# Attention stacks in DRAM with a row's groups side by side, read in two halves

### Which function is being tuned?

```python
norm = 1.0 / np.sqrt(KEY_DIM)                    # 16 heads, KEY_DIM 8
Q = jnp.einsum('bsd,hdk->hbsk', q, W_query)
K = jnp.einsum('bsd,hdk->hbsk', q, W_key)
V = jnp.einsum('bsd,hdv->hbsv', q, W_val)
scores = norm * jnp.einsum('hbqk,hbnk->hbqn', Q, K)
attn = jax.nn.softmax(scores, axis=-1)
heads = jnp.einsum('hbqn,hbnv->hbqv', attn, V)
out = jnp.einsum('hbqv,hve->bqe', heads, W_out)
...
h = _layernorm(x, axis=-1) * (1 + ca) + sa
x = x + ga * _L0_attn_ref(h, L0_attn_W_query, L0_attn_W_key, L0_attn_W_val, L0_attn_W_out)
```

### What does the change do?

The stacks lie in DRAM as 2 x 96 rows x 4 groups x 256, so that a row's groups are side by side; before, they lay head by head. The weights' columns are permuted to fit, and the dimensions of `kblk` are exchanged. A read takes two groups (2 KB of a row), each half with its own semaphore, so there are ten reads of a sample instead of five; the first wait for half 0 comes before step 0, that for half 1 before step 8. The reads of half 0 wait for the former sample's step 8 of shifted scores, those of half 1 for its last. The projection moves from step 3 to step 2, `high` from 4 to 3, `low` from 5 to 4; the output steps `heads`, `output`, `outputs_transposed` and the copy to `ots` move one or two steps later.

```diff
--- before.py
+++ after.py
@@ -42,10 +42,10 @@
 
 def row_constants():
 
-    rows = np.zeros((P, HG, HB), np.float32)
+    rows = np.zeros((P, HB, HG), np.float32)
     for g, i in itertools.product(range(HG), range(HB)):
         r = M_ROW + (g % 2) * 2 * HB + 2 * i
-        rows[r:r + 2, g, i] = 1.0
+        rows[r:r + 2, i, g] = 1.0
     return np.ascontiguousarray(rows)
 
 
@@ -130,7 +130,7 @@
 
         loads = sems("load", ["w2", "gate", "up0", "up1", "down", "down1", "wo", "weights", "rows", "gates0", "gates1", "gates2"])
         gate_rows = nc.dram_tensor("gate_rows", (4 * B, D), F32, kind="Internal").ap()
-        stacks = nc.dram_tensor("stacks", (2 * H * 3, DK, S), F32, kind="Internal").ap()
+        stacks = nc.dram_tensor("stacks", (2, M_ROW, HG, S), F32, kind="Internal").ap()
 
 
         T["norm"] = {"stats": sb("stats", [P, TB * SB, 6]), "mv": sb("mv", [P, TB * SB, 2]), "veps": sb("veps", [P, 8]),
@@ -140,7 +140,7 @@
                 return held.enter_context(nc.sbuf_tensor("a_" + name, shape, dt))
 
             T["qs"] = [hold(f"qs{i}", [P, HG, S], F32R) for i in range(2)]
-            T["kblk"] = [hold(f"kblk{i}", [P, HG, HB, S], F32R) for i in range(2)]
+            T["kblk"] = [hold(f"kblk{i}", [P, HB, HG, S], F32R) for i in range(2)]
             T["vaug"] = [hold(f"vaug{i}", [P, TB * H * QUAD + QUAD // 2]) for i in range(2)]
             T["nm"] = hold("nm", [P, TB, P])
             prepare(nc, T, A, loads, sems)
@@ -178,6 +178,14 @@
         def by_row(w, a):
 
             return w.rearrange("p (f i a) k -> p a f i k", i=HB, a=2)[:, a]
+
+        def by_digit(w, a):
+
+            return w.rearrange("p (i d f a) -> p a i d f", i=HB, d=DK, a=2)[:, a]
+
+        def by_head(w, a):
+
+            return w.rearrange("p (f i a) d -> p a i d f", i=HB, a=2)[:, a]
 
         sgn = tmp("sgn", [P, 4, B])
         raw = tmp("raw", [P, 4, B])
@@ -242,8 +250,7 @@
                 act.wait_ge(s["wqkv"], 3 * 16)
                 for a in range(2):
                     for j, w in enumerate((wq, wk)):
-                        nc.scalar.activation(by_group(T["wqk_hi"][:, j, :].rearrange("p (h k) -> p h k", k=DK), a), by_row(w[:, :, :], a),
-                                             ACT.Copy).then_inc(s["whi"], 1)
+                        nc.scalar.activation(by_digit(T["wqk_hi"][:, j, :], a), by_head(w[:, :, :], a), ACT.Copy).then_inc(s["whi"], 1)
                 for a in range(2):
                     nc.scalar.activation(by_group(T["wv"][:, :, :], a), by_row(wv[:, :, :], a), ACT.Copy).then_inc(s["whi"], 1)
 
@@ -255,15 +262,15 @@
                 for i in range(2):
                     nc.vector.memset(T["qs"][i][M_ROW:P, :, :].bitcast(F32), 0.0).then_inc(s["blocks"], 1)
                 dve.wait_ge(s["rows"], 16)
-                nc.vector.tensor_copy(T["kblk"][0][M_ROW:P, :, :, :], T["rows"][M_ROW:P, :, :].unsqueeze(3).to_broadcast([P - M_ROW, HG, HB, S])
+                nc.vector.tensor_copy(T["kblk"][0][M_ROW:P, :, :, :], T["rows"][M_ROW:P, :, :].unsqueeze(3).to_broadcast([P - M_ROW, HB, HG, S])
                                       ).then_inc(s["blocks"], 1)
                 dve.wait_ge(s["ct_ps"], 1)
                 nc.vector.tensor_copy(ct[:, :, :], ps[0][:, 0:2 * B]).then_inc(s["ct"], 1)
                 dve.wait_ge(s["whi"], 4)
                 for a in range(2):
                     for j, w in enumerate((wq, wk)):
-                        hi, lo = (by_group(T[name][:, j, :].rearrange("p (h k) -> p h k", k=DK), a) for name in ("wqk_hi", "wqk_lo"))
-                        nc.vector.tensor_tensor(lo, by_row(w[:, :, :], a), hi.bitcast(F32), ALU.subtract).then_inc(s["wlo"], 1)
+                        hi, lo = (by_digit(T[name][:, j, :], a) for name in ("wqk_hi", "wqk_lo"))
+                        nc.vector.tensor_tensor(lo, by_head(w[:, :, :], a), hi.bitcast(F32), ALU.subtract).then_inc(s["wlo"], 1)
                 dve.wait_ge(s["x"], 16)
                 norm_vector_stats(nc, dve, s, "f", [T["x"][:, t, :] for t in range(TB)], T["norm"], 1)
                 dve.wait_ge(s["mod_ps"], 1)
@@ -424,22 +431,24 @@
             def _(sp):
                 def write_stacks(b):
 
-                    need(sp, s["stack"], STACK_IN * b)
-                    rows = stacks[:, :, :].rearrange("(k h c) d s -> k c h d s", k=2, c=3)
+                    for half in range(2):
+                        need(sp, s[f"stack{half}"], STACK_IN * b)
+                    rows = stacks[:, :, :, :].rearrange("k (i c d) g s -> k c i (d g) s", i=HB, c=3)
                     for kind, c, name in ((0, 0, "qk_hi"), (1, 0, "qk_hi"), (0, 2, "qk_hi"), (1, 1, "qk_hi"), (0, 1, "qk_lo"), (1, 2, "qk_lo")):
                         src = qk_lo if name == "qk_lo" else qk_hi
                         sp.wait_ge(s[name], b + 1)
                         sp.dma_start(rows[kind, c], src[:, kind, :].bitcast(F32)).then_inc(s["stack_out"], 16)
 
-                def read_stacks(b, par):
-
-                    sp.wait_ge(s["stack_out"], STACK_OUT * (b + 1))
-                    need(sp, s["st_ps"], 16 * (b - 1))
-                    rows = stacks[:, :, :].rearrange("(k g i c) d s -> k i (c d) g s", k=2, g=HG, i=HB)
+                def read_stacks(b, half, par):
+
+                    if half == 0:
+                        sp.wait_ge(s["stack_out"], STACK_OUT * (b + 1))
+                    need(sp, s["st_ps"], 16 * (b - 2) + HALF * (half + 1))
+                    g = slice(2 * half, 2 * half + 2)
                     for i in range(HB):
-                        sp.dma_start(kblk[par][i * STACK:(i + 1) * STACK, :, i, :].bitcast(F32), rows[1, i]).then_inc(s["stack"], 16)
-                    sp.dma_start(qs[par][0:M_ROW, :, :].bitcast(F32),
-                                 stacks[0:3 * H, :, :].rearrange("(g n) d s -> (n d) g s", g=HG)).then_inc(s["stack"], 16)
+                        r = slice(i * STACK, (i + 1) * STACK)
+                        sp.dma_start(kblk[par][r, i, g, :].bitcast(F32), stacks[1, r, g, :]).then_inc(s[f"stack{half}"], 16)
+                    sp.dma_start(qs[par][0:M_ROW, g, :].bitcast(F32), stacks[0, :, g, :]).then_inc(s[f"stack{half}"], 16)
 
                 def gates_onto(i, site, dst):
                     rows = gate_rows[B * site:B * (site + 1), :].rearrange("(a b) d -> a b d", a=1)
@@ -460,10 +469,12 @@
                         gates_onto(2, L1F, T["gb"])
                     if nxt:
                         write_stacks(b + 1)
-                        read_stacks(b + 1, 1 - par)
+                        for half in range(2):
+                            read_stacks(b + 1, half, 1 - par)
 
                 write_stacks(0)
-                read_stacks(0, 0)
+                for half in range(2):
+                    read_stacks(0, half, 0)
                 sp.dma_start(gate_rows, T["g_rows"][:, :]).then_inc(loads["rows"], 16)
                 for dst, name in RAW:
                     sp.dma_start(dst[:, :], A[name]).then_inc(loads["weights"], 16)
@@ -589,10 +600,10 @@
                             negate(b, k // HALF)
                         if tail and k == 0:
                             output(b - 2, 0)
-                        if tail and k == 3:
+                        if nxt and k == 4:
+                            low(b + 1)
+                        if tail and k == 5:
                             output(b - 2, 1)
-                        if nxt and k == 5:
-                            low(b + 1)
                         if front and k == 6:
                             values(b, par)
                         if nxt2 and k == 8:
@@ -666,11 +677,11 @@
                     for k in range(16):
                         if back and k == 2:
                             maxima(b - 1, 1, 1 - par)
-                        if nxt and k == 4:
+                        if nxt and k == 3:
                             high(b + 1)
                         if back and k == 5:
                             products(b - 1, 0)
-                        if tail and k == 7:
+                        if tail and k == 8:
                             act.wait_ge(s["ot_ps"], b - 1)
                             need(act, s["xo"], b - 2)
                             nc.scalar.activation(ots[:, :], mb[:, 0:S], ACT.Copy).then_inc(s["ots"], 1)
@@ -730,14 +741,15 @@
                 def scores(b, k, par):
 
                     g, qt, ip = STEPS[k]
+                    if k % HALF == 0:
+                        pe.wait_ge(s[f"stack{k // HALF}"], STACK_IN * (b + 1))
                     if k == 0:
-                        pe.wait_ge(s["stack"], STACK_IN * (b + 1))
                         if isinstance(b, int) and b == 1:
                             pe.wait_ge(s["blocks"], 1)
                     if k > 1 or not isinstance(b, int) or b > 0:
                         pe.wait_ge(s["max"], 16 * b + k - 1)
-                    nc.tensor.matmul(ring[k % 2][:, :, :].rearrange("p a n -> p (a n)"), qs[par][0:M_ROW, g, qt * P:(qt + 1) * P],
```

(19 more changed lines are left out.)

### What does the profiler show before the change?

The page is one execution under the profiler, slowest core; times in us unless marked ns, Lnnn a source line. Parts: engine busy times, 40 slices in busy tenths (PEclk is TensorE's granted clock), DMA queues, the critical chain, the costliest instruction groups (busy, mean ns, idle before and its releaser), DMA issues. The chain is left out here.

```text
span 634.6 us, 9376 instructions
## 1 busy us (share of the span) xinstructions
PE 519.4 (82%) x3098; PEld 409.7 (65%) x3098; DVE 400.2 (63%) x1065; ACT 298.4 (47%) x513; POOL 150.5 (24%) x171
## 2 busy tenths in 40 slices
PE   2348889899986579889999999768736899999985
PEld 2235667666654458678777788456625788888874
DVE  7437877788777466786976867346633565555541
ACT  1106666667675335547446554322302344555452
POOL 4411110100000026454554556502111111111000
PEclk9999998999999589999999999668956899999999
DMA  9363333233221000000000000000000000000002
GB/s 205 91 179 85 97 100 99 64 88 95 56 78 56 18 0 2 0 0 2 0 2 2 0 1 2 0 1 0 2 0 1 0 2 1 0 0 2 2 7 60
DMA packets 34077, 22.16 MB, mean 35 GB/s; under 512 B 12699, under 2 KB 32757, under 8 KB 34037
## 3 DMA queue, kind: packets, MB, share of 16 engines
q1 hardware_dynamic: 27266, 21.45, 12.4%
q10 hardware_dynamic: 6770, 0.21, 0.6%
HBM read 14.29 MB, written 7.36 MB: 34 GB/s over the span
## 5 line engine op out<-in xcount | busy, mean ns | idle before, releaser
L587 DVE TENSOR_REDUCE a_mx<-a_ring 128x2 f32<-128x512 f32 x128 | 86.2, 686 | 36.2 <-PE a_ring L739 36.1
L954 POOL TENSOR_TENSOR e_aw_lo<-e_aw,e_aw_hi 128x512 fp32r<-128x512 f32 x68 | 88.4, 1307 | 67.7 <-ACT e_aw_hi L1105 67.6
L642 ACT ACTIVATE a_pt<-a_st 128x512 f32<-128x512 f32 x128 | 74.8, 596 | 39.4 <-PE a_st L762 38.4
L739 PE MATMUL a_ring<-a_kblk,a_qs 96*128 96x512 f32 x128 | 64.5, 510 | 21.4 <-DMA a_qs<-stacks 18.5
L1032 DVE TENSOR_TENSOR e_su<-e_sg,e_u 128x512 f32<-128x512 f32 x68 | 46.5, 684 | 37.8 <-PE e_u L1163 23.0
L1100 ACT ACTIVATE e_sg<-e_g 128x512 f32<-128x512 f32 x68 | 40.4, 594 | 52.4 <-PE e_g L1163 52.2
L762 PE MATMUL a_st<-a_qs,a_kblk 128*128 128x256 f32 x256 | 55.8, 300 | 1.2 <-ACT a_qs L634 1.2
L1105 ACT ACTIVATE e_aw_hi<-e_aw 128x512 fp32r<-128x512 f32 x68 | 42.4, 627 | 26.0 <-DVE e_aw L1041 24.4
L762 PEld LDWEIGHTS a_st<-a_qs,a_kblk 128*128 128x128 f32 x256 | 47.7, 196 | 10.3 <-ACT a_qs L634 3.4
L739 PEld LDWEIGHTS a_ring<-a_kblk,a_qs 96*128 96x128 f32 x128 | 25.9, 204 | 40.2 <-DVE a_mx L587 16.9
L1041 DVE TENSOR_TENSOR e_aw<-e_su,e_w 128x512 f32<-128x512 f32 x64 | 43.9, 688 | 8.2 <-POOL e_aw_lo L954 1.5
(11 more groups left out here) (318 smaller groups left out, 1173.7 us busy)
## 6 DMA issues: line engine op xcount, KB each, us to landing
stacks<-a_qk_hi SPq DMA_DIRECT2D x32, 128.0 KB, 2.4
a_kblk<-stacks SPq DMA_DIRECT2D x32, 96.0 KB
a_qs<-stacks SPq DMA_DIRECT2D x8, 384.0 KB
stacks<-a_qk_lo SPq DMA_DIRECT2D x16, 128.0 KB, 2.4
out_dram<-x SPq DMA_DIRECT2D x1, 896.0 KB, 4.6
p_wmod<-in_L_wmod_dram SPq DMA_DIRECT2D x2, 384.0 KB
wln_b<-n_L_ffn_expert_gate_dram SPq DMA_DIRECT2D x1, 512.0 KB, 11.0
raw<-n_L_ffn_expert_gate_dram SPq DMA_DIRECT2D x1, 512.0 KB, 9.0
```

Of the source, the lines that this page charges most:

```text
L587: nc.vector.tensor_reduce(mx[:, qt, g, 2 * ip:2 * ip + 2], ring[k % 2][:, :, :], AX.X, ALU.max).then_inc(s["max"], 1)
L642: nc.scalar.activation(pt[:, g % 2, nt, 2 * ip:2 * ip + 2, :], st[k % 2][:, :, :], ACT.Exp, scale=ATTN_SCALE).then_inc(s["pt"], 1)
L739: nc.tensor.matmul(ring[k % 2][:, :, :].rearrange("p a n -> p (a n)"), qs[par][0:M_ROW, g, qt * P:(qt + 1) * P], kblk[par][0:M_ROW, g, 2 * ...
L954: nc.gpsimd.tensor_tensor(aw_lo[:, n % HL, :], aw[:, n % AW, :], aw_hi[:, n % HL, :].bitcast(F32), ALU.subtract).then_inc(s["aw_lo"], 1)
```

### How fast was the old version?

| | before |
|---|---|
| median of 3 runs | 637.47 us (632.41 to 638.21) |
| profiled execution: its own time / its span | 636.39 us / 634.6 us |
| PE busy | 519.4 us (82%) |
| DVE busy | 400.2 us (63%) |
| ACT busy | 298.4 us (47%) |
| POOL busy | 150.5 us (24%) |
| DMA packets | 34077, 22.16 MB; 32757 of them under 2 KB |
| transfers to stacks, one of 128 KB | 2.4 us from issue to landing |

### What was expected?

Attention, some 150 of 636 us, was taken as paced by TensorE and VectorE, with TensorE waiting for stacks at each window's start. Gains of 8.7 us (seven windows) and 0.5 us (first) sum to 9.2: 628.3 us, range 622 to 634.5.

### What happened to the run time?

Run time went up by 5.5%.

The changed kernel is slower. It took 670.66 us (median of 4 runs, 666.48 to 671.47) where the kernel before took 635.66 us (4 runs, 632.41 to 638.21: the three of the table before and one more): ratio 1.0546, 95% interval 1.0495 to 1.0597, so 35 us more.

The account below looks back on a forecast made before the run.

Parts of the forecast that it names:

- TensorE's wait for the stacks at each window's first step: Attention: TensorE idles until a sample's stacks return from DRAM; 18.5 us in eight windows, 8.7 before the last seven, all to vanish.
- the serial chain: Behind each window's wait: projection, high part, low part, six writes, five reads in series; touched twice, 3.4 us sooner together.
- the half read: At a window's first score: only half of the bytes needed, so about 5 instead of 6.8 us after the reads' issue.
- the earlier projection: At the chain's start: the low part follows the maxima of step 4, so the chain starts 1.6 us sooner.
- the first window: Gains only from the half read, 1.8 us at most; five extra issues push back later loads, so counted as 0.5 us.
- one way to end slower: Reads of 24 rows of 2 KB spread badly over DMA engines: about 1 us more at each of eight windows, 645 us.
- little of the gain to be given back: In the attention: VectorE and ScalarE idle behind the same wait as TensorE, so little should be lost again; no size given.

### Why was the prediction wrong?

A gain of 9.2 us to 628.3 us was forecast, with a range of 622 to 634.5; the kernel took 670.66 us. The main cause is one that the prediction left out: the changed DRAM layout makes the outermost size of each write's destination 4 instead of 16, and the writes then run on 4 of the 16 DMA engines. With the rows reordered so that this size is 32, and nothing else altered ("with the writes mended" below), the changed kernel took 627.43 instead of 670.66 us. The reverse, the old kernel with a gap of 8 KB that breaks its writes into 4 blocks, took 684.38 us against 634.57 us without the gap.

- The forecast took TensorE's wait for the stacks at each window's first step as the price to win: 18.5 us, 8.7 of them before the seven windows behind the first, all seven to vanish. This holds for the kernel with the writes mended: all seven vanished, four windows fell from 74.7 to 66.5 us, and the load of the gates that is issued near the end of the attention came at 175.39 instead of 184.88 us, 9.5 us sooner. That this is so near to the 9.2 us of the forecast is partly luck, since the reordered rows are also written 1 us faster than those of the kernel before (5.29 against 6.28 us in one window), a gain that no term of the forecast held.
- It said that the change touches the serial chain twice, at the projection and at the reads, and so gave the six writes between them no change. This step failed. Their bytes and their number stayed, their destination's shape did not. From first write to first read the chain took 10.74 us in place of 6.28 in the windows compared, 11.2 in place of 6.2 on average over seven, at a mean DMA share of 0.23 and 73 GB/s in place of 0.45 and 123 GB/s. The rearrangement string of the write stood in the diff.
- It expected the half read to bring the first score 1.8 us sooner after the reads are issued. Right: in the changed kernel the mean over seven windows fell from 6.05 to 4.17 us, 1.9 us less. It paid back well under half of the 5.0 us that the writes had lost.
- It expected the earlier projection to start the chain 1.6 us sooner, counted at the low part. With the writes mended the low part did come sooner, 95.78 - 92.08 = 3.70 us behind a window's second score, before 82.00 - 76.12 = 5.88. But the writes of the low part stand in the queue behind the four of the high part, which were being issued until 97.73 us, and so the chain gained only what the first write gained, 0.9 us: 95.27 - 92.08 = 3.19 us from second score to first write, before 80.24 - 76.12 = 4.12. In the changed kernel nothing was left of it (96.19 - 91.99 = 4.20 us), and the first two scores had drifted apart (91.99 - 88.98 = 3.01 us, before 76.12 - 74.46 = 1.66), in a stretch in which the granted clock was at the lower of its two levels (0.50 from 89 to 92 us).
- It gave the first window a gain of 0.5 us. With the writes mended its first score came 39.79 - 37.75 = 2.0 us sooner; in the changed kernel it came 3.5 us later.
- It named one way to end slower: reads of 24 rows that spread badly over the DMA engines, 645 us. The mechanism was the right one at the wrong transfers. The question how a transfer's shape spreads over the engines was put to the reads and not to the writes, and the price was too low by 26 us.
- It expected little of the gain to be given back. The medians bear that out (637.76 to 627.43 us with the writes mended). In the one traced execution of that kernel, though, 5.3 of the 9.5 us were lost again behind the attention, at a granted clock of 0.89 instead of 0.91; why it fell there stays open.

Where the 35 us lie: in four windows of each trace the changed kernel took 87.7 us, the old one 74.7 us. Of these 13.0 us, 15.2 - 6.1 = 9.1 us are longer waits for the stacks. The other 3.9 us go with the clock: the mean granted clock of the stretch fell from 0.98 to 0.88, and TensorE's busy time for the same work rose from 67.4 to 72.5 us. Over the whole attention the wait grew by 23.2 us (18.5 to 41.7) and TensorE's busy time in the kernel by 13.6 us (519.4 to 533.0), together about the size of the loss (34.2 us between the profiled spans). That the idling itself brings the clock down is read from where the low clock stands, in the changed kernel behind each of the four waits of these windows (3.1 to 4.6 us), in the kernel before behind the longest of its four alone (1.96 us; 0.57 from 96 to 99 us); it was not tested by itself.

### What carries over to other kernels?

When a DRAM layout is changed for the sake of the reads, write down the shape of every transfer that touches it, both sides, and look at the outermost size first: here a layout that split it into 4 blocks confined the writes to 4 engines, once in the changed kernel and once by a gap in the old one. Two orders of the same 24 rows differ by some 43 us (670.66 and 627.43). In a trace, a mean DMA share that sits flat near a simple fraction through a stretch of transfers is the sign (here 0.26 to 0.28 in every us from 75 to 83, and 4 of 16 is 0.25); and where a serial chain goes through DRAM, time each leg (issue to issue, issue to first use), as a gain in one leg can hide the loss in another.

### What did the runs show of the hardware?

- Transfers of 128 KB in pieces of 1 KB went at 81 GB/s with a share of 0.25, about 20 GB/s for each of 4 engines. Where their destination had 16, 32 or 128 as its outermost size, writes of the same bytes went at 123 to 153 GB/s with a share of 0.40 to 0.45 over the whole stretch. At such shares the engines were idle over half of the time, so they were not what bound these writes; issuing the six took 3.7 us of the 5.3 to 6.3 us where the size was 16 or 32.
- A gap of 8 KB that nothing reads or writes cost 49.8 us (634.57 to 684.38 us). Without it the four blocks of 32 rows lie at one pitch, and the DMA share of 0.40 in place of 0.23 says that they were written as one dimension of 128 rows and not as 4 blocks.
- An idle TensorE went with more loss than the idling. In the changed kernel the granted clock was 0.50 (1.2 GHz) from 133 to 136 us, behind a wait of 4.20 us, and a score matmul took 0.78 us at 93.30, behind a wait of 4.55 us, and 0.40 us at 95.23, once the clock had come back. With the seven waits gone it was 1.00 (2.4 GHz) throughout four windows.
